# Layer 0: the mean rows stored by one transfer from ScalarE, the maximum rows by SyncE ahead of x1 and the upward maxima

### Which function is being tuned?

```python
m, a = 2x2 max and mean of gn(x);  gate = sigmoid((m + a) * mlp_w + 2 * mlp_b)
out = conv1x1(concat([gn(x) * gate, gn(x)])) + conv_b          # fs
cm = jnp.max(out, axis=1, keepdims=True)                        # maximum over the channels
ca = jnp.mean(out, axis=1, keepdims=True)                       # mean over the channels
att = conv7x7(concat([cm, ca])) + convout_b
x = x + sigmoid(att) * out                                      # x1
```

### What does the change do?

SyncE issues the four stores of the maximum rows directly behind the windows, ahead of the stores of x1 and the upward maxima. ScalarE issues the mean rows, with one transfer in place of four; the matrix that forms the means puts the four images on every eighth partition, so that the sixteen rows (4 image rows of 4 images) lie at partitions 0, 8, ..., 120. The count of transfers for one tile's maps falls from 8 to 5.

```diff
-            MAP_DMAS, WIN_DMAS = 16 * 2 * ROWS, 16 * 2 * SET
+            MAP_DMAS, WIN_DMAS = 16 * (1 + ROWS), 16 * 2 * SET
+            SPREAD = LANES // SET
...
 SyncE, between WINDOW and SUMMED:
+                        if got := stage(img, j, u, MAPPED):
+                            at, t, n = got
+                            k = (u - MAPPED) % 2
+                            images = bass.ds(SET * at, SET)
+                            sp.wait_ge(maxes_out, n + 1)
+                            passed(sp, passed_sp)
+                            for r in range(ROWS):
+                                sp.dma_start(maps[images, bass.ds(HALO + first_row(t) + r, 1), 0].rearrange(
+                                    "a r (k w) -> (r k) a w", w=LANES),
+                                    max_rows[WB * r:WB * (r + 1), k, :].rearrange("p (a w) -> p a w", w=LANES)
+                                    ).then_inc(maps_stored[k], 16)
...
 SyncE, behind SUMMED:
-                        if got := stage(img, j, u, MAPPED):
-                            at, t, n = got
-                            k = (u - MAPPED) % 2
-                            images = bass.ds(SET * at, SET)
-                            sp.wait_ge(means_out, n + 1)
-                            passed(sp, passed_sp)
-                            for r in range(ROWS):
-                                sp.dma_start(maps[images, bass.ds(HALO + first_row(t) + r, 1), 1].rearrange("a r w -> (a r) w"),
-                                             mean_rows[LANES * r:LANES * r + SET, k, :]).then_inc(maps_stored[k], 16)
...
 ScalarE, last in a step:
-                            act.wait_ge(maxes_out, n + 1)
+                            act.wait_ge(means_out, n + 1)
                             passed(act, passed_act)
-                            for r in range(ROWS):
-                                act.dma_start(maps[images, bass.ds(HALO + first_row(t) + r, 1), 0].rearrange(
-                                    "a r (k w) -> (r k) a w", w=LANES),
-                                    max_rows[WB * r:WB * (r + 1), k, :].rearrange("p (a w) -> p a w", w=LANES)
-                                    ).then_inc(maps_stored[k], 16)
+                            act.dma_start(maps[images, bass.ds(HALO + first_row(t), ROWS), 1].rearrange("a r w -> r a w"),
+                                          mean_rows[0:P:SPREAD, k, :]).then_inc(maps_stored[k], 16)
...
 VectorE, set up once:
-                        dve.memset(row_mean[lanes(a), a:a + 1], 1.0 / LANES).then_inc(biased, 1)
+                        dve.memset(row_mean[lanes(a), SPREAD * a:SPREAD * a + 1], 1.0 / LANES).then_inc(biased, 1)
```

### What does the profiler show before the change?

One profiled execution on the slowest core, in us unless ns is written; L12 is line 12 of the kernel. 1 busy time (PEld: TensorE's weight loads), 2 busy tenths in 40 slices (PEclk: granted clock), 3 DMA queues, 4 the chain that ended last, 5 costly groups with the idle time before them and its releaser, 6 DMA issues. The chain is left out here.

```text
span 7733.2 us, 192549 instructions
## 1 busy us (share of the span) xinstructions
PE 5307.4 (69%) x72024; PEld 2141.7 (28%) x72024; DVE 6502.8 (84%) x6987; ACT 2744.8 (35%) x3334; POOL 2797.5 (36%) x2068
## 2 busy tenths in 40 slices
PE   0003676767666666676666666768888888888888
PEld 0001222222222222232222232223333333333333
DVE  9997777777777777777777777779999999999999
ACT  0001444444444444444444444422222222222222
POOL 0001545454555454454445454422222222222222
PEclk9999888788888877888778888889999999999999
DMA  9994666666666666666666666689888888988887
GB/s 414 425 428 185 220 228 220 230 218 229 220 226 221 214 222 210 224 225 219 225 216 222 225 220 219 209 307 331 309 308 309 307 311 284 310 312 306 311 306 229
DMA packets 557837, 2040.59 MB, mean 264 GB/s; under 512 B 159424, under 2 KB 159808, under 8 KB 426096
## 3 DMA queue, kind: packets, MB, share of 16 engines
q1 hardware_dynamic: 355952, 1485.51, 53.6%
q0 software_dynamic: 119296, 537.15, 20.5%
q10 hardware_dynamic: 81920, 8.45, 0.9%
HBM read 1208.47 MB, written 822.28 MB: 263 GB/s over the span
## 5 line engine op out<-in xcount | busy, mean ns | idle before, releaser
L607 PE MATMUL banks<-win,wa 32*32 32x512 f32 x32768 | 2519.7, 716 | 1318.1 <-DMA win<-maps 1254.8
L422 POOL TENSOR_TENSOR fs<-fs,xs 128x2048 f32<-128x2048 f32 x256 | 1161.0, 4535 | 1956.4 <-DVE ups_rows L555 1943.1
L607 PEld LDWEIGHTS banks<-win,wa 32*32 32x32 f32 x32768 | 947.5, 119 | 2108.7 <-issue 2060.0
L520 DVE SCALAR_TENSOR_TENSOR fs<-banks,fs 128x1024 f32<-128x1024 f32 x512 | 626.0, 1223 | 1000.2 <-ACT banks L432 982.9
L617 PE MATMUL banks<-xs,w_mix_now 32*32 32x512 f32 x8192 | 1393.8, 727 | 49.9 <-issue 30.0
L794 ACT ACTIVATE yt<-banks,st 128x512 f32<-128x512 f32 x1024 | 648.1, 684 | 1984.8 <-PE banks L832 1706.3
L770 POOL DMA_DIRECT2D out_y<-yt x1024 | 613.1, 605 | 2041.5 <-ACT yt L794 2001.3
L432 ACT ACTIVATE banks<-banks,vecs 128x1024 f32<-128x1024 f32 x512 | 557.1, 1088 | 2104.8 <-PE banks L607 1718.4
L617 PE MATMUL banks<-gated,w_mix_now 32*32 32x512 f32 x8192 | 1289.1, 682 | 6.2 <-issue 6.1
L555 DVE TENSOR_TENSOR ups_rows<-fs,ups_rows 128x512 f32<-128x512 f32 x1024 | 706.0, 689 | 31.2 <-POOL fs L422 4.9
L934 DVE TENSOR_TENSOR down<-xt,down 128x512 f32<-128x512 f32 x1024 | 703.4, 687 | 0.0
(11 more groups left out here) (85 smaller groups left out, 5644.1 us busy)
## 6 DMA issues: line engine op xcount, KB each, us to landing
xa<-in_x SPq DMA_DIRECT2D x128, 2048.0 KB, 23.4
xs<-in_x POOLq DMA_DIRECT2D x256, 1024.0 KB, 7.3
x<-fs SPq DMA_DIRECT2D x256, 1024.0 KB, 6.8
ups<-ups_rows SPq DMA_DIRECT2D x256, 1024.0 KB, 9.1
xt<-x SPq DMA_DIRECT2D x256, 1024.0 KB, 9.4
up<-ups SPq DMA_DIRECT2D x128, 2048.0 KB, 12.4
out_y<-yt POOLq DMA_DIRECT2D x1024, 256.0 KB, 9.3
win<-maps SPq DMA_DIRECT2D x2048, 64.0 KB
```

Source lines behind the costliest of these rows:

```text
L422: pool.tensor_tensor(fs[:, v, :], fs[:, v, :], xs[:, v, :], ALU.add).then_inc(x1s, 1)
L520: dve.scalar_tensor_tensor(rows, att_half[e], 1.0, rows, ALU.mult, ALU.mult, accum_out=x1_sums[:, e, bass.ds(n, 1)]).then_inc(products[e], 1)
L607: last = pe.matmul(banks[lanes(a), 4 + 2 * e + g, :], wa[lanes(r), h, e, :], win[lanes(r), (u - ATTEND) % 2, place, SHIFTS * h:SHIFTS * h ...
```

### What were the times without the change?

| quantity | value |
|---|---|
| time, median of 3 runs | 7680.87 us (7675.62 to 7686.04) |
| the profiled execution: its own time, its span | 7734.85 us, 7733.2 us |
| busy share of the span | PE 69%, DVE 84%, ACT 35%, POOL 36% |
| x1 store, 1024 KB, issue to landing (median) | 6.8 us |
| upward maxima store, 1024 KB, issue to landing (median) | 9.1 us |
| all DMA traffic | 2040.59 MB |

### What was expected?

A ring through SyncE was taken to bound layer 0. Of up to 5 us saved a turn, half of the gain was counted, 2.1 us a step or 530 us of 256 steps, giving 7150 us; range 6780 to 7560 us.

### Faster or slower?

The edit saved 5.4% of the run time.

| quantity | before | after |
|---|---|---|
| time, median | 7678.24 us (7661.8 to 7686.04, 4 runs) | 7260.43 us (7251.22 to 7279.54, 4 runs) |
| ratio after to before | | 0.9462, 95% interval 0.9437 to 0.9487 |
| the profiled execution, its time | 7734.85 us | 7256.56 us |

The kernel became faster by 5.4%: 418 us, or 1.63 us for each of the 256 steps of layer 0. The forecast was 7150 us, in a range of 6780 to 7560 us. The profiled execution of the kernel before was itself 57 us longer than the median, so traces compared with each other show 478 us, or 1.87 us a step.

What follows compares the result with a forecast made beforehand.

Steps and rivals of the forecast that it cites:

- a ring through SyncE: Layer 0: window loads, x1 and upward maxima, mean rows, then waiting for their landing pace the loop; one turn 18.8 us.
- The landing at 3 us in place of 6.5: SyncE's wait from the mean rows' issue to the next windows, 6.5 us, becomes a landing of about 3 us.
- these two issues leave the ring: SyncE's issues of x1 and the upward maxima, about 1.5 us, fall into the wait for the small rows.
- Issue stays about 10.4 us: SyncE's issue of window loads (6.0 us) and four small-row stores (4.4 us) stays about 10.4 us a turn.
- ScalarE's relief as a second gain: ScalarE loses over 3 us of issue, behind which its next sigmoid had waited 4.07 us.
- half of the gain, 2.1 us a step: Layer 0: only half of the gain is counted on, 2.1 us a step, or 530 us of 256 steps.
- up to 5 us: SyncE's ring: issues leaving it and the shorter landing save up to 5 us of a turn of 18.8.
- the DMA traffic as a limit: Layer 0, once the ring is shorter: DMA traffic, which must rise from 217 GB/s, is among what holds; no time given.
- The strongest way to the other side: Windows behind 2 MB of stores land later, TensorE starts each step 1 us later: about 7940 us; chance of slower 0.10.

### Why was the prediction right, and which terms were mis-sized?

**What bounded layer 0: right.** It was said that no engine fills the loop and that a ring through SyncE paces it: windows, large stores, mean rows, wait for their landing. Issuing the four mean stores ahead of x1 and the upward maxima, with nothing else changed, brought the kernel to 0.9544 of its time, out of 0.9462 for the whole change. Everything but that order, with x1 and the upward maxima kept ahead, gave 1.0064. The main cause of the gain is thus the order: the small rows of `maps`, for which the next windows wait, no longer go out behind 2 MB of stores. SyncE's wait for them fell from 889 to 378 us between 600 and 4400 us, and its turn from 17.0 to 15.1 us at the mean.

**The landing at 3 us in place of 6.5: the direction was right, the saving of 3.5 us was mis-sized.** The 6.5 us were read from one turn of 18.8 us, and the mean turn was 17.0. Over all turns, 5.0 us passed from SyncE's last small store to the next windows before, and 4.3 us after, now with the issues of x1 and the upward maxima inside. Where the landing ended the wait, it came 4.6 us after the last mean row was issued before and 3.6 us after the last maximum row now: about 1 us saved. That these two issues leave the ring was right: from the end of the windows' issue to the next windows the turn shrank from 10.8 to 8.1 us, of which 1.0 us is cheaper issue of the small stores. The overlap and the earlier landing together brought 1.8 us, where the sum had 5. A new wait of 0.88 us a tile, for ScalarE to copy the maximum rows out of PSUM (214.6 us in all), was not in the forecast.

**"Issue stays about 10.4 us" (windows and small stores on SyncE): wrong in both parts, with the sum near.** The stores got cheaper to issue (a mean store 268 ns ahead of the large stores against 847 ns behind them; four small stores 2.5 us a turn in place of 3.5), but the window loads, now behind the large stores, got dearer: 7.1 us for eight at the mean, against 6.2. The sum is 9.6 us against 9.7.

**ScalarE's relief as a second gain: not borne out.** It was said that the sigmoid waits 4.07 us behind four issues. With ScalarE relieved and the order as before, the kernel took 7761.87 us, against 7715.12 of the kernel before. With ScalarE still issuing the four maximum stores, but x1 and the upward maxima held back until they were out, it took 0.9458 of the time of before, as the whole change does. The sigmoid's idle time was 1780.1 us before and 1785.2 us with the relief and the order as before. The move of the maximum rows to SyncE matters as a way to get them out ahead of the large stores. That this is also the step from 0.9544 (the order alone) to 0.9462 is likely and not shown, as the large stores were held back only in the kernel with one mean transfer.

**Four transfers made one: worth next to nothing.** The prediction counted no gain for it beyond ScalarE's. Alone it gave 0.9958; with four transfers in its place in the kernel after, the ratio was 0.9433 against 0.9462.

**The size: the term "half of the gain, 2.1 us a step" was too large; it measured 1.63 us,** 418 us in place of 530. The "up to 5 us" before the halving was far too large, and the halving was a guess without a sum behind it, so it is in part luck that the forecast came as near as it did. The sigmoid's wait on VectorE fell by 2.69 us a tile, more than the 2.1 forecast. But 0.85 us a tile went into a wait that the sum did not have: the load of x. It landed in 10.4 us in place of 7.3, with the DMA engines at 245 GB/s in place of 219, and VectorE's idle time before it rose from 49.0 to 261.4 us in the stretch. The forecast named the DMA traffic as a limit, but gave it no price. The place of the load accounts for it, more than the traffic: within 4 us after a store of x1 it took 11 to 12 us to land at the median in both kernels and otherwise about 7 us, and the share of loads at that place rose from 29 of 214 to 123 of 241. With the order alone changed, the DMA engines already moved 240 GB/s, and the load landed in 7.2 us. No run moved the load by itself.

**The strongest way to the other side, windows that land later and start TensorE later: it did not come.** The windows took 0.9 us a turn longer to issue, but they start 2.8 us sooner after the ones before are out. TensorE's idle time that the windows end fell from 1062.9 to 409.8 us between 600 and 4400 us.

The Trainium skill says in "DMA: Bandwidth & Descriptors", section "Issuing engines are not separate DMA queues", that transfers started by ScalarE, SyncE or GpSimd run on the same 16 DMA engines and interleave, and that issuing from several engines saves only issue time. The runs here agree: putting the maximum rows on ScalarE's queue did not protect them from SyncE's stores (0.9685), and holding those stores back did (0.9458). The Trainium skill also advises there, in "Rules for kernel authors", to make many small transfers one large one. Here four of 8 KB made one of 32 KB brought 0.4% behind the large stores (0.9958), and nothing that can be measured ahead of them (0.9433 with four, 0.9462 with one).

What stays open: by what path a large store slows a small one on the other queue. The traces show both a longer issue and a later landing, and no run separates the two. It is also open why one mean transfer in place of four, with the maximum rows left to ScalarE, lost part of the gain (0.9685 against 0.9544).

### What carries over to other kernels?

Find the small transfer on whose landing the next step waits, and issue it ahead of the bulk stores, on every queue: here a bulk store on another engine's queue delayed it too, and a wait that held the bulk back made the kernel 2.3% faster. If the wait grows by as much as the issue shrinks, as it did here with one transfer in place of four, it was the landing that ended the wait, and fewer issues don't help. Once the ring is shorter the loop runs into the next load, so price the other transfers, too: look at what each will stand behind. And read the mean of many turns and not one: here one turn showed 6.5 us where the mean was 5.0. Add up all waits for the same data, as a wait that falls on one queue can rise on another.

### What did the runs show of the hardware?

- The time that an engine needs to issue a small DMA depends on what was issued just before it. The store of 8 KB of mean rows took 268 ns at the median ahead of two stores of 1 MB, and 847 ns behind them; the maximum rows on SyncE took 355 and 967 ns.
- This reaches the other queue: with SyncE's large stores held back until the four stores of the maximum rows on ScalarE were issued, one of these took 327 ns at the median in place of 450, and SyncE's wait for them fell from 1149.8 to 261.7 us.
- A load of 1 MB issued within 4 us after a store of 1 MB on another queue took 11 to 12 us to land at the median, and about 7 us otherwise.
- The granted clock of TensorE in layer 0 rose from 0.82 to 0.88 with its idle time before the windows' matmuls down from 1114.7 to 580.1 us, and the mean of one such matmul fell from 718 to 685 ns. In these traces the 32x512 matmuls right behind a wait take about 1.0 us and later ones about 0.6 us, as at the two levels of 1.2 and 2.4 GHz. Of the 32768 matmuls on windows, 7869 took 1.0 us or more before and 5723 after. How much of the gain this is was not measured.
